# Wide attention: who writes the key mask into the banks of the scores for the maxima

**Trace summary.** How to read it: one execution, slowest core, us unless ns; L and a number is a source line. 1 busy time by engine, 2 the same in 40 slices (tenths; PEclk the granted TensorE clock), 3 DMA queues, 4 the chain that set the end, 5 groups by cost and what they waited for, 6 DMA issues and landing times.

```text
span 2184.6 us, 39079 instructions
## 1 busy us (share of the span) xinstructions
PE 2018.1 (92%) x15561; PEld 1506.7 (69%) x15561; DVE 1194.3 (55%) x2693; ACT 745.4 (34%) x1487; POOL 568.1 (26%) x758
## 2 busy tenths in 40 slices
PE   7998799978999999997998999979999999999798
PEld 3555688844569999983554566758867777676687
DVE  4665122259974222227776777567724545456687
ACT  4442111134321111123444444222234343332674
POOL 2321200056534100016433655400000000000376
PEclk9998899999989999997999999999999999999799
DMA  3002677611106399951101211773200000000000
GB/s 102 2 2 99 255 290 287 235 49 35 39 9 224 134 331 334 331 172 52 59 12 54 82 77 63 266 305 110 85 1 1 1 1 1 1 11 11 1 18 23
DMA packets 64183, 227.37 MB, mean 104 GB/s; under 512 B 13826, under 2 KB 38914, under 8 KB 49027
## 3 DMA queue, kind: packets, MB, share of 16 engines
q1 hardware_dynamic: 59396, 212.29, 27.1%
q0 software_dynamic: 4608, 12.59, 1.8%
HBM read 183.43 MB, written 41.42 MB: 103 GB/s over the span
## 4 chain that ended last, share of the span: by engine, by line
PE 81%; DVE 9%; ACT 4%; issue 3%; POOL 2%; DMA 1%; SPq 0%; DVEq 0%; POOLq 0%; ACTq 0%
PE bank L1288 15%; PE bank L1302 7%; PE bank L917 6%; PE bank L1890 5%; PE bank L1831 5%; PE bank L1778 4%; PE bank L464 4%; PE bank L487 4%; PE bank L138 3%; PE bank L424 3%; PE bank L975 3%; PE bank L910 3%; PE bank L985 3%; PE bank L2324 2%; PE bank L460 2%
## 5 line engine op out<-in xcount | busy, mean ns | idle before, releaser
L1288 PE MATMUL bank<-block_T,expert_w 128*128 128x128 f32 (+1 forms) x2352 | 279.8, 277 | 1.6 <-issue 1.6
L1288 PEld LDWEIGHTS bank<-block_T,expert_w 128*128 128x128 f32 (+1 forms) x2352 | 271.2, 189 | 14.0 <-issue 9.3
L1492 DVE TENSOR_TENSOR hidden<-silu,bank 128x256 f32<-128x256 f32 x202 | 78.6, 390 | 283.4 <-ACT silu L1379 283.4
L155 POOL TENSOR_SCALAR ln_var_eps<-ln_mean_var 128x1 f32<-128x1 f32 x128 | 30.9, 241 | 778.8 <-DVE ln_mean_var L150 778.4
L1379 ACT ACTIVATE silu<-bank 128x256 f32<-128x256 f32 x202 | 72.5, 359 | 403.4 <-PE bank L1288 402.0
L1302 PE MATMUL bank<-expert_w,hidden 128*128 128x256 f32 (+1 forms) x588 | 141.6, 383 | 0.0
L627 DVE TENSOR_REDUCE row_max<-bank 128x4 bf16<-128x512 f32 x192 | 122.7, 680 | 10.4 <-PE bank L446 10.0
L1831 PE MATMUL bank<-x_normed,dispatch 128*128 128x256 f32 x512 | 117.4, 384 | 6.5 <-POOL dispatch L2086 6.5
L749 POOL MEMSET values_of_two_heads<- 128x1024 f32 x4 | 3.7, 947 | 454.1 <-PE bank L1302 454.1
L569 ACT ACTIVATE probsT<-bank 128x512 f32<-128x512 f32 x128 | 69.5, 594 | 150.6 <-PE bank L464 149.8
L1089 DVE RECIPROCAL recips<-bank 128x512 f32<-128x512 f32 x32 | 107.5, 3358 | 20.9 <-PE bank L975 20.9
(11 more groups left out here) (298 smaller groups left out, 4199.6 us busy)
## 6 DMA issues: line engine op xcount, KB each, us to landing
expert_w<-in_L_experts SPq DMA_DIRECT2D x39, 1536.0 KB, 9.0
expert_w<-in_L_experts SPq DMA_DIRECT2D x23, 2176.0 KB, 9.0
combine_exp_rows<-slot_logits SPq DMA_DIRECT2D x16, 1024.0 KB, 3.9
expert_w<-in_expert_w SPq DMA_DIRECT2D x11, 1024.0 KB, 7.8
dispatch<-combine_exp_rows SPq DMA_DIRECT2D x10, 1024.0 KB, 5.5
block_rows<-sorted_x SPq DMA_DIRECT2D x62, 128.0 KB, 8.7
sorted_y<-block_out SPq DMA_DIRECT2D x62, 128.0 KB, 8.9
slot_logits<-combine_exp_rows SPq DMA_DIRECT2D x6, 1024.0 KB, 4.7
```

What stands on the lines that cost most here:

```text
L1288: mm = t.matmul(c.banks[o][0:m, at:at + P], w[:, col:col + m], x_in[:, k, :], start=k == 0, stop=k == KD - 1)
L1492: v.tensor_tensor(self.hid[s % 2][0:m, gr[0]:gr[0] + len(gr), :], self.silu[number % 2][0:m, 0:size].rearrange("p (c t) -> p c t", t=P), c ...
```

**Starting point.**

| | before |
|---|---|
| time, median of 3 runs | 2187.66 us |
| profiled execution, its own time | 2185.82 us |
| its span | 2184.6 us |
| TensorE matmul busy | 2018.1 us (92%) |
| VectorE busy | 1194.3 us (55%) |
| ScalarE busy | 745.4 us (34%) |
| GpSimd busy | 568.1 us (26%) |
| share of TensorE in the chain that ended last | 81% |
| products of one row (L933) | 64, from 1636.7 to 1985.8 us |

**Computes.**

```python
def _L3_xattn_ref(X_Q, X_KV, key_padding_mask, W_Q, W_K, W_V, W_O):   # 16 heads of 64
    Q = _split_heads(X_Q @ W_Q, KEY_SIZE)
    K = _split_heads(X_KV @ W_K, KEY_SIZE)
    V = _split_heads(X_KV @ W_V, VALUE_SIZE)
    E = jnp.einsum('bhqd,bhkd->bhqk', Q, K)
    E = jnp.where(key_padding_mask[:, None, None, :], -jnp.inf, E)
    A = jax.nn.softmax(E / jnp.sqrt(jnp.float32(KEY_SIZE)), axis=-1)
    Yp = jnp.einsum('bhqk,bhkd->bhqd', A, V)
    ...
    Y = Yp.transpose(0, 2, 1, 3).reshape(b, sq, h * dv) @ W_O
    return Y
...
    x = x + jnp.tanh(g_xattn[3]) * _L3_xattn_ref(_layernorm(x, axis=-1), ctx_1024, mask_BxS2_bk0, L3_xattn_W_Q, L3_xattn_W_K, L3_xattn_W_V, L3_xattn_W_O)
```

**Modification.** In every unit but the first, ScalarE writes -BIG times the key mask into banks 0 and 1, by two copies of 128 x 512, from a table in which the mask stands in all 128 rows (one DMA with a broadcast source fills it at the start of the stage). The first copy waits until VectorE has read the maxima of the unit before. TensorE waits for both copies in place of making the two products of one row, and adds its scores to what stands in the banks. In ScalarE's order the copies of unit u+1 come behind the exponentials of unit u-1 and ahead of the evictions of step u.

```diff
@@ -862,6 +862,7 @@
         self.o_col = [t("attn_outT", [P, tiles, P]) for _ in range(2)]
         self.mask_row, self.neg_row = t("key_mask_row", [1, T], U8), t("key_neg_row", [1, T], BF16)
         self.mask_col, self.neg_col = t("key_mask_col", [P, B], U8), t("key_neg_col", [P, B])
+        self.mask_all = t("key_mask_of_all", [P, T], U8)
 
         sig = c.named
         self.weights_loaded, self.mask_loaded = sig("attention_weights", 16), sig("key_mask_loaded", 16)
@@ -869,6 +870,7 @@
         self.projected = sig("projected")
         self.q_kept, self.k_kept, self.v_kept = sig("queries"), sig("keys"), sig("values")
         self.scored, self.maxed = sig("scores_for_max"), sig("row_maxima")
+        self.masked, self.mask_spread = sig("banks_with_key_mask"), sig("key_mask_of_all_loaded", 16)
         self.shifted, self.exped = sig("scores_less_max"), sig("probabilities")
         self.weighed, self.o_kept = sig("values_weighed"), sig("attention_normed")
         self.o_projected = sig("attention_projected")
@@ -920,6 +922,7 @@
 
     def pe_scores_for_max(self, u):
 
+
         c, t = self.c, self.c.nc.tensor
         b, half = u // 2, u % 2
         g, ts = b // self.group, slice(b % self.group * P, (b % self.group + 1) * P)
@@ -928,10 +931,12 @@
             t.wait_ge(*self.keeper((g, "k", self.tiles - 1)))
         if u == 0:
             t.wait_ge(*self.set_up.at(3))
-        c.take(0, 1)
-        for j in range(2):
-            t.matmul(c.banks[j].rearrange("p (h k) -> p h k", h=4), c.onesb[0:1, 0:P],
-                     self.neg_row[0:1, None, b * P:(b + 1) * P].to_broadcast([1, 4, P]), start=True, stop=False, skip_group_check=True)
+            c.take(0, 1)
+            for j in range(2):
+                t.matmul(c.banks[j].rearrange("p (h k) -> p h k", h=4), c.onesb[0:1, 0:P],
+                         self.neg_row[0:1, None, 0:P].to_broadcast([1, 4, P]), start=True, stop=False, skip_group_check=True)
+        else:
+            t.wait_ge(*self.masked.at(2 * u))
         for i in range(4):
             for j in range(2):
                 r, m = slice(64 * j, 64 * j + 64), 4 * half + i
@@ -1033,6 +1038,16 @@
         a.activation(exact[g % 2][:, m, :], bank[:, 0:self.tok], ACT.Copy).then_inc(*c.astep.up())
         a.activation(rough[g % 2][:, m, :], bank[:, 0:self.tok], ACT.Copy).then_inc(*kept.up())
 
+    def act_mask(self, u):
+
+        c, a, b = self.c, self.c.nc.scalar, u // 2
+        if u == 1:
+            a.wait_ge(*self.mask_spread.at(1))
+        a.wait_ge(*self.maxed.at(u))
+        for j in range(2):
+            a.activation(c.banks[j].rearrange("p (h k) -> p h k", h=4),
+                         self.mask_all[:, None, b * P:(b + 1) * P].to_broadcast([P, 4, P]), ACT.Copy, scale=-BIG).then_inc(*self.masked.up())
+
     def act_exp(self, u):
         c, a = self.c, self.c.nc.scalar
         a.wait_ge(*self.shifted.at(u + 1))
@@ -1063,6 +1078,8 @@
                 k += 1
             if 1 <= u <= units:
                 self.act_exp(u - 1)
+            if u + 1 < units:
+                self.act_mask(u + 1)
             for x in self.behind[u]:
                 self.act_project(x)
             self.ahead.ahead_act(u)
@@ -1156,6 +1173,7 @@
         self.tail.attention_may_begin(q)
         q.dma_start(self.mask_row, d["mask_row"]).then_inc(*self.mask_loaded.up())
         q.dma_start(self.mask_col, d["mask_col"]).then_inc(*self.mask_loaded.up())
+        q.dma_start(self.mask_all, d["mask_row"].to_broadcast([P, T])).then_inc(*self.mask_spread.up())
         self.ahead.ahead_sp()
 
 
```

**Effect.** New time over old: 1.003, so close to no change.

After the change the kernel takes 2192.8 us (median of 7 runs, 2191.24 to 2197.56), before it 2186.94 us (median of 7 runs, those of the first table and four more). The ratio after to before is 1.003, with a 95% interval of 1.002 to 1.0039: slower by about 5.9 us. The profiled execution has a span of 2190.0 us (before 2184.6).

A forecast was written before the change was run, and what follows sets the result against it. TensorE was taken to set the pace, busy 100.00 of 100 us. From 2187.7 us, 16.4 off for products, 21 added for delayed projections and 0.4 near the end gave 2192.7 us; predicted 2192.5 us, range 2181 to 2198.

The forecast's parts named there:

- The mechanism: Copies queued on ScalarE ahead of the projections' evictions delay TensorE by 1.0 us in each of 21 units, outweighing 16.4 us removed.
- The gain: One-row products removed from TensorE in 31 of 32 units: 0.53 us per pair, 16.4 us, in full unless ScalarE makes it wait.
- The length of the copies: Two 512-column copies per unit behind the exponentials: 0.60 us each, the pair holding ScalarE's queue for about 1.0 us.
- No slack, and nothing given back: At the projections' two banks: a ScalarE delay passes to TensorE whole and the ring gives none back; 21 us lost.
- The number of steps, 21: Units where projections follow the scores, three of each four, seven times; each loses 1.0 us, 21 us lost.
- elsewhere the copies are covered by the output projection: Outside the 21 units, the output projection or other work covers the copies, except in one unit near the end, some 0.4 us.
- The wait near the end for the copies: In one unit near the end nothing covers the copies: some 0.4 us lost.

**Why the prediction was right.**

The forecast was 2192.5 us, a little slower; measured were 2192.8 us. The mechanism was right; that the number came out within 0.3 us is in part luck, as the sum at the end of this list shows. The main cause of the loss is that ScalarE makes the two mask copies right behind the exponentials and ahead of the evictions of the projections, and that the two banks of the projections leave no slack: TensorE stands still for about 1.03 us in each of 21 steps, 21.6 us in all, while the products it was spared are worth at most 0.53 us in each of 30 units, about 16 us. With the products kept and the same copies written into tiles that nobody reads, the kernel took 2211.3 us, 23.6 more than before (2187.7 in the same comparison), with 21 stalls of 1.0 us. With the copies moved behind the evictions in seven of the 21 steps, six of the seven became 0.53 us shorter than before the change, where the change had made them 0.50 us longer; in the seventh nothing covered the copies.

Point by point:

- The gain: 0.53 us for each unit, 31 x 0.53 = 16.4 us, by the time from the start of one pair of products to the start of the scores behind it. Right, but for one unit of 31 as far as the products alone go. With neither products nor copies the kernel took 2172.5 us, 15.2 less than before (2187.7); 27 steps in a row were 0.52 to 0.54 us shorter. Near the end, where TensorE waits for VectorE's quotient anyway, the saving only made that wait longer (1.68 to 2.31 us). The busy time of a product (379 ns, 0.60 us for the pair) would have said 0.60; the distance between starts was the right measure.
- The length of the copies: a pair was put at about 1.0 us of ScalarE's queue, from an eviction of 512 columns (0.60 us) less the overlap. Right: a copy of the mask takes 0.60 us, a pair 1.12 us, and the pair moves the eviction behind it from 1.27 to 2.31 us after the start of the projections, by 1.04 us or 0.52 us a copy; the stall is that delay. The Trainium skill, in "ScalarE: Activation LUTs" under "What ACT_TABLE_LOAD costs", gives 186 ns and 0.833 ns for each element of an ACTIVATE with immediate scale and bias, by which 512 columns would take 613 ns, an estimate; the trace has 600 ns, which agrees within 2%.
- No slack, and nothing given back: right. Before the change the weight load of the third projection already waited 0.39 us for the eviction, while the matmuls ran on without a gap. After it, the step is longer by the whole 1.03 us less 0.53; six projections in a row did not win anything back.
- The number of steps, 21, and that elsewhere the copies are covered by the output projection: right. With copies only in seven of the steps without projections, the kernel took 2184.5 us, 3.2 less than before, and each of these steps was 0.53 us shorter. The two exceptions follow.
- One term was left out, and the forecast that everything but one unit near the end is covered was wrong there: at the start of the stage nothing stands on TensorE between the scores of unit 0 and those of unit 1, so that the copies for unit 1 are exposed; TensorE waits 2.60 us for them, where before it waited 1.39 us for the maxima. From the scores of unit 0 to those of unit 1 are 3.00 us (1636.48 to 1639.48), before 2.32, in spite of the products left out there; from the first product of one row to unit 0's products with the values it is 1.4 us more in all (13.93 to 15.31 us), of which 0.5 us are step 1's stall less the products spared behind it, and 0.7 us stand between the two scores. The remaining 0.2 us stand in a stretch whose mean granted clock was lower (0.53 in place of 0.75 from 1639.4 to 1646.2 us), so they may be the clock's. The uncovered copies thus cost 0.7 us more than the products there.
- The wait near the end for the copies (the other uncovered step) was put at 0.4 us and cost 0.15 us: TensorE waited 2.38 us for the copies, but before the change it waited 1.68 us for VectorE in the same place.

In the profiled executions the steps add up to + 7.3 us for the stage with the clock's fall near its end left out (1.4 at its start, 20 x 0.50, less 7 x 0.53, 0.15 near the end, and 0.53 less in the step after). The forecast had 5.0 us for the same: 16.4 gained, 21 and 0.4 lost. The span grew by 5.4 us only, and the median by 5.9 us. Between 7.3 and 5.4 us stand three things: 1.6 us lost where TensorE's clock fell near the end of the stage, 2.7 us won behind it in code that is the same (the last section), and 0.8 us because the stage began earlier (first product of one row at 1635.95 in place of 1636.74), behind code that is the same too. So the forecast's sum was 2.3 us too small, and differences elsewhere hid this: 1.4 us are missing at unit 1 (0.7 lost where 0.5 had been counted as gained, and the 0.2 us beside the lower clock), 0.6 in the stalls (1.03 in place of 1.0 us each) and 0.3 at unit 30, whose gain was counted too. Which of the three differences elsewhere are due to the change and which differ from execution to execution, one profile of each kernel can't tell.

That the scores may be added to what ScalarE has written: the Trainium skill, in "PSUM — Partial Sum Buffer" under "Terms", says that only TensorE's instructions change the mark that tells a product to add or to overwrite; unit 0's products set it here. No trace or run here shows the mark.

**What to carry to other kernels.**

Moving work from the engine that sets the pace to one that is idle 60% of the time gained here only where the second engine was not just then on the way back to the first: read what stands behind the insertion point in its queue, and whether the banks behind it have slack. Here the share of busy time (ScalarE 38%) said nothing, and the row of one weight load that already waited 0.39 us for an eviction told where the delay would go. The price of an inserted instruction was the distance from its start to the next start on its engine, times the steps in which TensorE waited for what stood behind it; the same copies were free in the steps where the output projection, 3.6 us of TensorE's work, came before the scores that needed them.

**What the runs showed of the hardware.**

TensorE's granted clock fell in some executions near the end of the stage and not in others. Between the products with the values of units 28 and 29 (step 30), where TensorE has just waited some 2 us, the rows of after and of before (start us, length us):

```profile
1983.13 0.40 PE L943 MATMUL bank<-keys_bf,queries_bf 64*128 64x128 bf16 x8 [2.38 <-ACT bank L1048]
...
1983.45 1.72 PE L980 MATMUL bank<-probsT,values 128*64 128x128 f32 x16
...
1984.95 1.92 PE L980 MATMUL bank<-probsT,ones_of_a_head 128*64 128x128 f32 x16
```

```profile
1976.43 1.09 PE L975 MATMUL bank<-probsT,values 128*64 128x128 f32 x16 [1.68 <-DVE attn_outT L1091]
...
1977.35 1.04 PE L975 MATMUL bank<-probsT,ones_of_a_head 128*64 128x128 f32 x16
```

The same sixteen products take 1.92 us in place of 1.04 (the granted clock from 1984 to 1987 us is 0.50 after the change and 1.00 before it, that is 1.2 and 2.4 GHz); the step is 1.08 us longer where 0.53 less was due. The mean granted clock from there to the last unit's products is 0.94 after and 1.00 before (columns: the stretch, its length, busy us and count of PE, PEld, DVE, ACT, POOL, granted clock, DMA share, GB/s; after first):

```profile
1983.45:2011.52 28.07, 27.44 (x232) 20.59 (x229) 16.24 (x16) 7.85 (x13) 0.79 (x2) 0.94 0.00 1
```

```profile
1976.40:2003.42 27.02, 26.37 (x231) 19.22 (x231) 16.38 (x16) 6.93 (x11) 0.79 (x2) 1.00 0.01 1
```

The wait for the copies is not what decides it: the kernel without products and copies (wait 2.31 us) and the one with the copies aside (wait 1.68 us, as before the change) had the same fall, and the one with copies behind the evictions in even steps, which has the same wait for the copies (2.38 us), had none.

From the last unit's products with the values to the end, code that is the same in all of them, the six profiled executions took either 181.2 to 181.5 us (before, and three experiments) or 178.3 to 178.5 us (after, and the experiment with later copies):

```profile
2003.42:2184.60 181.18, 154.97 (x974) 129.21 (x973) 135.57 (x962) 103.38 (x143) 94.46 (x123) 0.92 0.04 13
```

```profile
2011.52:2190.00 178.48, 152.10 (x974) 126.40 (x973) 135.49 (x962) 103.37 (x143) 94.26 (x123) 0.93 0.04 13
```

The mean clock is 0.92 before and 0.93 after. So the same code took nearly 3 us more or less, about as much as the 3.2 us gained with copies in seven steps alone; steps counted one by one agreed within 0.02 us where whole times did not within 2 us.
